# An audio tower on one core: v evicted by ScalarE with its bias from a bfloat16 matmul, and two reorderings in the second stage

## The chip, the core and the metric

One kernel runs on one core of a Trainium2 chip: TensorE (PE) does matmuls, VectorE (DVE), ScalarE (ACT) and GpSimd (POOL) elementwise work, SyncE (SP) starts transfers. Each engine works through its own queue in order and waits on semaphores for the others. The metric is the device time of one execution in microseconds (us), lower is better.

## What is computed

Five stages on 32 sequences of 235 positions and 128 features (`P`), all in float32. In short:

```
h = conv tokens(x) + pos
h = h + ssm(layernorm(h))                 # diagonal state space
h = h + gate * (layernorm(h) @ We[idx] + be[idx])   # one of 16 experts per sequence
x3 = layernorm(h)
q = relu(x3 Wq + bq); k = relu(x3 Wk + bk); v = x3 Wv + bv; a = sigmoid(x3 Wa + ba)
s = a_t * s + k_t v_t ;  z = a_t * z + k_t ;  y = (q_t s) / (q_t z + 1e-6)   # scan over time
h = h + y
x4 = layernorm(h); logits = x4 Wswitch + bswitch; the best of 16 experts per token, with a
capacity of 564 tokens each; out = h + (expert(x4) or x4) * probability
```

## The kernel before, in words

The work is cut into 16 units (`U`) of two sequences (`BU`). A first stage (`first`) does convolution, state space and the statistics of its unit. A second stage (`second`) does the rest up to the routing, and it is software-pipelined: in turn `u` it handles the expert matmul and the layer norm of unit `u`, the projections of unit `w = u - 1`, the gated attention of unit `v_ = u - 2`, and the attention output and routing of unit `y = u - 3` (`z = u - 4` for the stores). `stages` runs `first` 16 times, overlaps three turns of both, and then runs `second` alone up to turn 19. A last part sends the tokens, sorted by expert, through the expert matmuls and scatters the results with indirect transfers on GpSimd.

There is no scheduler: the order of each queue is the order in which its function (`second` of each engine) is written, and `need(engine, name, value)` puts a wait on a semaphore in front of the next instruction. Four PSUM pairs of two banks hold everything; `pair[0]` holds the a projection and k (bank 0), q (bank 1) and then, once ScalarE has read these (`q_ready`, `k_ready`), v of the same unit: per sequence two tiles of `VX` = 161 columns (128 of v, 16 logits of the switch, one for the denominator, 16 for the residual's share of the logits).

The scan is solved by doubling. `near_level` (L609) forms 32x32 blocks of k against q, first the diagonal ones (k with q, and k with `qs` = q*a for level 1), then the levels 2, 4, 8, 16; `far_level` (L618) does levels 32 and 64; the cross matmuls (L725) multiply the first tile of k with the second of qs, once level 64 is in. Between levels VectorE multiplies qs (`grow_q`, L1195) and k (`grow_k`, L1201) by products of a (`products`, L1187), and masks the result into `near` (`merge`, L1212); each level adds one to the semaphore `grown`. ScalarE places `near` and the far blocks into `attn` (L891, L897) and the cross block last (L902, `cross_placed`). The matmuls with v (L661, L662, L664) then give numerator and denominator, which VectorE reads from L1256 on (`den`). TensorE's queue at the end of a turn is: levels 32 and 64, ranks (L703 to L708), diagonal matmuls, cross matmuls, transposes of u3t (L732); the next turn begins with the v matmuls and the a projection (L651).

Layer norm 3 of unit `u`: VectorE's statistics (L1216, L1221), ScalarE's log, std3 and rstd (L832 to L837), VectorE's shift (L1322), ScalarE's four u3t (L881), TensorE's transposes, ScalarE's copy to u3 (L907). ScalarE then loads the table for the sigmoid (L843), computes a (L845), loads the other table back (L847), writes the plain rows of unit `z` (L853) and copies h out of PSUM (L864, L865, `h2_ready`), for which VectorE waits with its next statistics.

v is evicted by VectorE at L1367: one addition of the two banks, 128x644, and of the bias row `bvx`, repeated over the four tiles. GpSimd's h2c (L420) reads v, TensorE's a projection of the next turn (L651) waits for it, since it overwrites bank 0. `bvx` itself is completed once, in `gate_read` of the first stage (L1080), just ahead of the copies of `pick` and `gT` (L1081, L1082), for which TensorE waits at L562 of that turn.

## Time and profile before

| | us |
|---|---|
| median of 3 runs | 587.65 |
| lowest, highest | 586.44, 588.78 |
| profiled execution | 589.72 |
| its span | 587.9 |

| engine | busy us | share of the span |
|---|---|---|
| PE, matmul | 430.5 | 73% |
| PE, weight load | 311.0 | 53% |
| DVE | 407.4 | 69% |
| ACT | 271.9 | 46% |
| POOL | 247.2 | 42% |

How to read it: the profiled execution is one execution with the profiler on; the span is from its first to its last instruction. Busy time counts an instruction's whole length, and neighbours on one engine overlap a little, so the start of the next instruction, not the end of this one, says what an instruction costs its engine. A wait is put in brackets behind the row of the instruction that waited. Matmuls in float32 are issued as two instructions each, so x8 in a row can be four matmuls.

### The profile page before, as it was taken

Reading aid. Unit: us, or ns where it says so; the run is one execution under the profiler, and the core shown is the slowest. Engines: PE = TensorE matmul, PEld = TensorE weight load, DVE = VectorE, ACT = ScalarE, POOL = GpSimd, SP = SyncE. Lnnn points to the kernel's source line nnn. Section 1 sums busy time; section 2 is a strip of 40 time slices with the busy share of each in tenths; the row PEclk is TensorE's granted clock in tenths of the full one; section 3 lists DMA queues with packets and bytes.
Section 4 is the critical chain, followed back from the end, with each engine's and each line's share of the span. In section 5 each row is a group of like instructions: output and inputs, shape, how many; then the busy total and the mean of one; then the engine's idle time right before and its main releaser. Section 6 shows DMA issues by size and latency. Waiting matters only on the chain.

```text
span 587.9 us, 14379 instructions
## 1 busy us (share of the span) xinstructions
PE 430.5 (73%) x5226; PEld 311.0 (53%) x5226; DVE 407.4 (69%) x1573; ACT 271.9 (46%) x617; POOL 247.2 (42%) x369
## 2 busy tenths in 40 slices
PE   1889999999997488878888888888874557545200
PEld 1666666656654156656666666666653437445100
DVE  6957676666765338999999999899988409535410
ACT  1222433324234277778788888788873323111000
POOL 4001011020040122345666566666444426777773
PEclk9989999999999679989999999999997679855555
DMA  5042121121210000011111111111000046111000
GB/s 176 18 161 89 45 89 47 51 84 46 66 42 1 9 11 11 13 44 45 45 39 40 39 37 38 31 39 31 26 25 25 22 128 221 44 39 34 11 20 1
DMA packets 26727, 29.15 MB, mean 50 GB/s; under 512 B 5287, under 2 KB 21269, under 8 KB 26400
## 3 DMA queue, kind: packets, MB, share of 16 engines
q1 hardware_dynamic: 21872, 23.37, 12.8%
q0 software_dynamic: 4352, 4.47, 2.9%
q8 instruction: 42, 0.69, 0.5%
q10 hardware_dynamic: 432, 0.38, 0.2%
q14 instruction: 29, 0.24, 0.1%
HBM read 15.06 MB, written 17.69 MB: 56 GB/s over the span
## 4 chain that ended last, share of the span: by engine, by line
PE 32%; DVE 27%; ACT 13%; POOL 13%; issue 12%; DMA 2%; DVEq 0%; POOLq 0%; SPq 0%
POOL out L467 11%; PE pair L509 4%; DVE k L1201 3%; PE pair L609 3%; PE pair L562 3%; PE pair L569 3%; ACT u3t L881 3%; DVE qs L1195 3%; DVE state L1140 3%; PE pair L581 2%; PE pair L651 2%; PE pair L661 2%; DVE ln_stats L1216 2%; PE pair L573 2%; DVE pay L1271 2%
## 5 line engine op out<-in xcount | busy, mean ns | idle before, releaser
L452 POOL DMA_INDIRECT slots<-pay,slot x64 | 67.2, 1050 | 22.3 <-issue 14.6
L395 POOL TENSOR_TENSOR qs<-xin 128x248 f32<-128x248 f32 x16 | 13.0, 814 | 136.2 <-DMA xin<-in_x 136.2
L467 POOL DMA_INDIRECT out<-res,u x56 | 54.9, 981 | 29.1 <-issue 16.8
L609 PEld LDWEIGHTS pair<-qs,k 128*32 128x32 f32 x2560 | 30.7, 114 | 52.6 <-DVE near L1212 40.3
L651 PE MATMUL pair<-u,wqka 128*128 128x470 f32 x96 | 51.1, 617 | 1.9 <-issue 1.0
L609 PE MATMUL pair<-qs,k 128*32 128x32 f32 x2560 | 40.1, 201 | 16.3 <-DVE near L1212 15.7
L407 POOL TENSOR_SCALAR h<-h,gbias 128x235 f32<-128x235 f32 x32 | 31.0, 970 | 34.9 <-DMA wsel<-in_we 34.9
L761 PE MATMUL pair<-wexp_c,ut 128*128 128x128 f32 x128 | 25.0, 357 | 26.9 <-DVE res L1388 26.9
L1388 DVE SCALAR_TENSOR_TENSOR res<-pair,u 128x128 f32<-128x128 f32 x56 | 15.8, 344 | 40.5 <-DMA out<-res,u 24.0
L1195 DVE TENSOR_TENSOR qs<-qs,prod 128x256 f32<-128x256 f32 x96 | 37.9, 395 | 7.5 <-PE pair L609 5.1
L420 POOL TENSOR_TENSOR h2c<-v,std 128x64 f32<-128x64 f32 x16 | 4.7, 292 | 88.3 <-DVE v L1367 77.3
L503 PE MATMUL pair<-xin,plain 128*128 128x236 f32 x128 | 31.4, 393 | 12.3 <-DVE plain L1006 12.3
L1201 DVE TENSOR_TENSOR k<-k,prod 128x256 f32<-128x256 f32 x96 | 38.6, 402 | 0.0
L761 PEld LDWEIGHTS pair<-wexp_c,ut 128*128 128x128 f32 x128 | 21.8, 258 | 30.6 <-issue 26.5
L800 ACT ACTIVATE sq<-pair 128x470 f32<-128x470 f32 x16 | 9.0, 563 | 61.1 <-PE pair L557 61.1
L618 PE MATMUL pair<-qs,k 128*32 128x32 f32 (+1 forms) x384 | 18.6, 211 | 21.2 <-DVE k L1201 15.6
L503 PEld LDWEIGHTS pair<-xin,plain 128*128 128x128 f32 x128 | 26.1, 207 | 14.2 <-DVE plain L1006 12.3
L516 PE MATMUL pair<-qs,wconv 128*128 128x234 f32 x128 | 33.1, 364 | 0.0
L509 PEld LDWEIGHTS pair<-qs,wconv 128*128 128x128 f32 x128 | 25.5, 199 | 13.3 <-issue 12.2
L509 PE MATMUL pair<-qs,wconv 128*128 128x236 f32 x128 | 32.0, 376 | 0.0
L881 ACT ACTIVATE u3t<-h,ln_shift,ln_rstd 128x128 f32<-128x128 f32 x64 | 26.4, 482 | 10.8 <-DVE ln_shift L1322 10.8
L516 PEld LDWEIGHTS pair<-qs,wconv 128*128 128x128 f32 x128 | 24.4, 191 | 12.6 <-issue 11.9
(247 smaller groups left out, 1219.1 us busy)
## 6 DMA issues: line engine op xcount, KB each, us to landing
slots<-empty SPq DMA_DIRECT2D x12, 393.0 KB, 3.5
xin<-in_x SPq DMA_DIRECT2D x15, 248.0 KB, 2.8
u<-slots SPq DMA_DIRECT2D x14, 262.0 KB, 4.0
wsel<-in_we SPq DMA_DIRECT2D x32, 64.0 KB, 2.9
out<-plain SPq DMA_DIRECT2D x16, 128.0 KB
out<-plain SPq DMA_DIRECT2D x16, 107.0 KB
wexp<-in_wexp SPq DMA_DIRECT2D x1, 1024.0 KB, 4.8
bexp<-in_bexp SPq DMA_DIRECT2D x1, 1024.0 KB, 6.8
```

The lines of the kernel that those rows point to most:

```text
L407: pool.tensor_scalar(own, own, gbias[:, at:at + 1], None, ALU.add)
L452: pool.indirect_dma_start(out=slots, out_offset=bass.IndirectOffsetOnAxis(ap=slot[zp][:, m:m + 1], axis=0), in_=pay[zp][:, m, :], in_offse ...
L467: pool.indirect_dma_start(out=out, out_offset=bass.IndirectOffsetOnAxis(ap=rows[e][:, m, P + 2:P + 3].bitcast(I32), axis=0), in_=res[e % R ...
L503: mm = pe.matmul(psD[:, 0:BU * LE].rearrange("p (b t) -> p b t", b=BU), wdiff[:, j, :], xin[par][:, :, 1, 2 * j:2 * j + LE], start=(j == 0 ...
L509: mm = pe.matmul(psA[:, 0:BU * LE].rearrange("p (b t) -> p b t", b=BU), wconv[:, 2 * j, :], sums[par][:, 0, :, 2 * j:2 * j + LE], start=(j ...
L516: mm = pe.matmul(psO[:, 0:BU * LO].rearrange("p (b t) -> p b t", b=BU), wconv[:, 2 * j + 1, :], sums[par][:, 1, :, 2 * j:2 * j + LO], star ...
L609: mm = pe.matmul(near_at(n, b)[32 * g:32 * g + 32, m * 32:m * 32 + 32], kk[:, at:at + 32], qq[:, at:at + 32], start=True, stop=True)
L651: pe.matmul(two(bk[bank][:, 0:W]), wqka[:, i, :], u3[wp][:, :, 0:L], start=True, stop=True)\
L761: mm = pe.matmul(bk[6 + e % 2][:, m * P:(m + 1) * P], ut[e % 2][:, m, :], wexp_c[:, e, :], start=True, stop=True)
L881: nm = act.activation(u3t[:, m, :], by_token(u)[:, m, :], ACT.Identity, scale=ln[0]["rstd"][:, m:m + 1], bias=ln[0]["shift"][:, m:m + 1])
L1195: tt(qr, qr, tl.to_broadcast(shape), ALU.mult)
L1201: last = tt(kl, kl, tr.to_broadcast(shape), ALU.mult)
```

## The change

Four edits. (1) VectorE's addition L1367 is taken out; ScalarE copies the two banks to v instead, as the last step of its turn, behind the copy to u3 and ahead of the table load of the next turn. (2) The bias comes into PSUM by a matmul ahead of the v matmuls of each bank: all-ones weights against `bvp`, a bfloat16 tile of 2 x 161 columns that is zero but for the rows 0, 32 and 64, which hold the bias row split in three bfloat16 parts; the v matmuls then accumulate. `bvp` is cleared by one more memset on GpSimd and filled by ten VectorE operations in `gate_read`, between the copies of `bvx` and `pick`. (3) On VectorE the shift of layer norm 3 moves ahead of the logits, the merge of level 16 and the maximum. (4) On TensorE the cross matmuls move ahead of the diagonal ones, and with them their wait for `grown`.

```diff
+        bvr = sb("bvr", [P, 2, VX])
+        bvp = sb("bvp", [P, TPB, VX], BF16)
...
+            pool.memset(bvp[:, :, :], 0.0).then_inc(s["pads_ready"], 1)
...
                     for half in (1, 0):
                         if half == 0:
                             need(pe, "k_ready", w + 1)
+                        pe.matmul(bk[half][:, 0:TPB * VX], ones_bf[:, :], bvp[:, :, :].rearrange("p t f -> p (t f)"),
+                                  start=True, stop=False, skip_group_check=True)
                         for t in range(TPB):
                             mm = pe.matmul(bk[half][:, t * VX:(t + 1) * VX],
-                                           u3[wp][:, half, t * TILE:(t + 1) * TILE], wvx[:, :], start=True, stop=True)
+                                           u3[wp][:, half, t * TILE:(t + 1) * TILE], wvx[:, :],
+                                           start=False, stop=(t == TPB - 1), skip_group_check=True)
                     mm.then_inc(s["v_mm"], 1)
...
                 gate(1, u - GATE_2)
+                if live(v_):
+                    need(pe, "grown", v_ * LV + 7)
+                    for b in range(BU):
+                        mm = pe.matmul(far_ps[:, 1, b * P:(b + 1) * P], kf[:, b * LP:b * LP + TILE],
+                                       qs[vp][:, b * LP + TILE:(b + 1) * LP], start=True, stop=True)
+                    mm.then_inc(s["lv128"], 1)
                 if live(w):
                     need(pe, "qs_ready", w + 1)
...
                         near_level(1, b, kw, qs[wp]).then_inc(s["lv1"], 1)
-                if live(v_):
-                    need(pe, "grown", v_ * LV + 7)
-                    for b in range(BU):
-                        mm = pe.matmul(far_ps[:, 1, b * P:(b + 1) * P], kf[:, b * LP:b * LP + TILE],
-                                       qs[vp][:, b * LP + TILE:(b + 1) * LP], start=True, stop=True)
-                    mm.then_inc(s["lv128"], 1)
...
                     act.copy(u3[par][:, :, :].rearrange("p b t -> p (b t)"), bk[6]).then_inc(s["u3_ready"], 1)
+                if live(w):
+                    need(act, "v_mm", w + 1)
+                    need(act, "h2c_ready", w - 1)
+                    act.copy(v[wp][:, :, :].rearrange("p (b t) f -> p b (t f)", b=BU),
+                             pair[0][:, :, 0:TPB * VX]).then_inc(s["v_ready"], 1)
...
-                        dve.tensor_copy(bvx[:, P:P + E], ps[:, 3 * E:4 * E]).then_inc(s["fold_dve"], 1)
+                        then(dve.tensor_copy(bvx[:, P:P + E], ps[:, 3 * E:4 * E]))
+                        hi, mid, lo = bvp[0:1, 0, :], bvp[32:33, 0, :], bvp[64:65, 0, :]
+                        dve.tensor_copy(hi, bvx[0:1, :])
+                        dve.tensor_copy(mid, bvx[32:33, :])
+                        then(dve.tensor_copy(lo, bvx[64:65, :]))
+                        dve.tensor_tensor(bvr[32:33, 0, :], bvx[32:33, :], mid, ALU.subtract)
+                        then(dve.tensor_tensor(bvr[64:65, 0, :], bvx[64:65, :], lo, ALU.subtract))
+                        dve.tensor_copy(mid, bvr[32:33, 0, :])
+                        then(dve.tensor_copy(lo, bvr[64:65, 0, :]))
+                        then(dve.tensor_tensor(bvr[64:65, 1, :], bvr[64:65, 0, :], lo, ALU.subtract))
+                        then(dve.tensor_copy(lo, bvr[64:65, 1, :]))
+                        dve.tensor_copy(bvp[:, 1, :], bvp[:, 0, :]).then_inc(s["fold_dve"], 1)
...
                 grow_k(4, 16)
-                if live(y):
-                    after(y, 3)
-                    step(tt(r["logit"][:, :, :], r["scaled"][:, :, :], per_expert(bswitch[:, :]), ALU.add))
-                merge(4, 16)
-                if live(y):
-                    after(y, 4)
-                    step(dve.tensor_reduce(r0["top"][:, :], r["logit"][:, :, :], AX_X, ALU.max))
                 if live(u):
...
                     stt(ln[0]["shift"][:, :], ln[0]["agg"][:, :, 0], -1.0, ln[0]["rstd"][:, :], ALU.mult, ALU.mult)\
                         .then_inc(s["shift3"], 1)
+                if live(y):
+                    after(y, 3)
+                    step(tt(r["logit"][:, :, :], r["scaled"][:, :, :], per_expert(bswitch[:, :]), ALU.add))
+                merge(4, 16)
+                if live(y):
+                    after(y, 4)
+                    step(dve.tensor_reduce(r0["top"][:, :], r["logit"][:, :, :], AX_X, ALU.max))
...
-                if live(w):
-                    need(dve, "v_mm", w + 1)
-                    need(dve, "h2c_ready", w - 1)
-                    tt(v[wp][:, :, :].rearrange("p (b t) f -> p b t f", b=BU),
-                       pair[0][:, :, 0:TPB * VX].rearrange("p b (t f) -> p b t f", t=TPB),
-                       bvx[:, :].rearrange("p (x o f) -> p x o f", x=1, o=1).to_broadcast([P, BU, TPB, VX]), ALU.add)\
-                        .then_inc(s["v_ready"], 1)
```

In the order of TensorE's queue, end of one turn of the second stage, before (names: `pair` are the PSUM banks, number left out):

```order
420 L609 MATMUL pair<-q,k 32x32 x8
421 L609 MATMUL pair<-qs,k 32x32 x8
422 L609 MATMUL pair<-q,k 32x32 x8
423 L609 MATMUL pair<-qs,k 32x32 x8
424 L725 MATMUL pair<-qs,k 128x128 x2
425 L732 MATMUL pair<-cst,u3t 128x128 x4
426 L661 MATMUL pair<-v,attn 128x145
427 L662 MATMUL pair<-v,attn 128x145
428 L664 MATMUL pair<-v,attn 128x145
```

and the same place of the change, where line numbers are its own:

```order
440 L714 MATMUL pair<-seen,ones_bf 128x64 x4
441 L722 MATMUL pair<-qs,k 128x128 x2
442 L612 MATMUL pair<-q,k 32x32 x8
443 L612 MATMUL pair<-qs,k 32x32 x8
444 L612 MATMUL pair<-q,k 32x32 x8
445 L612 MATMUL pair<-qs,k 32x32 x8
446 L738 MATMUL pair<-cst,u3t 128x128 x4
447 L664 MATMUL pair<-v,attn 128x145
448 L665 MATMUL pair<-v,attn 128x145
449 L667 MATMUL pair<-v,attn 128x145
```

The two cross matmuls (128x128, L725, now L722) stand ahead of the 32 diagonal ones (32x32), right behind the ranks; transposes and AV matmuls follow as before.

ScalarE's queue at the turn from one unit to the next, in the change:

```order
219 L897 COPY attn<-near 32x2x2x32 x4
220 L903 COPY attn<-pair 32x2x2x32 x2
221 L903 COPY attn<-pair 64x2x2x64
222 L908 COPY attn<-pair 128x2x128
223 L913 COPY u<-pair 128x512
224 L917 COPY v<-pair 128x644
225 L849 ACT_TABLE_LOAD
226 L851 ACTIVATE a<-pair,cols 128x2x235
227 L853 ACT_TABLE_LOAD
```

Here the copy v (L917) is new, between the copy to u3 and the table load; the other rows stood in this order before.

```order
511 L1217 TENSOR_TENSOR qs<-qs,prod 128x16x16
512 L1331 TENSOR_TENSOR r_scaled<-r_raw,ln_rstd 128x64
513 L1223 TENSOR_TENSOR k<-k,prod 128x16x16
514 L1337 SCALAR_TENSOR_TENSOR ln_shift<-ln_agg,ln_rstd 128x4
515 L1341 TENSOR_TENSOR r_logit<-r_scaled,bswitch 128x64
516 L1234 COPY_PREDICATED near<-cst,pair 128x128
517 L1345 TENSOR_REDUCE r_top<-r_logit 128x4
518 L1349 TENSOR_TENSOR r_shifted<-r_logit,r_top 128x64
```

This is VectorE's queue around the shift in the change: the shift (L1337, before L1322) now stands three places further ahead, before logit, merge and maximum.

## Rows read from the trace of the kernel before

**Rows 1.** Page, part 1: busy us, share of span, instructions
```profile
PE 430.5 (73%) x5226; PEld 311.0 (53%) x5226; DVE 407.4 (69%) x1573; ACT 271.9 (46%) x617; POOL 247.2 (42%) x369
```

**Rows 2.** Windows: PE, PEld, DVE, ACT, POOL busy us; clock; DMA
```profile
310.00:325.00 15.00, 12.89 (x278) 9.69 (x278) 14.31 (x70) 12.42 (x31) 9.04 (x15) 1.00 0.15 39
```

**Rows 3.** Source line 1367: ns min/median/max, first and last start
```profile
L1367 DVE TENSOR_TENSOR v<-pair,bvx x16: 796/798/822, 216.2 to 441.6; 128x644 f32<-128x644 f32 x16
```

**Rows 4.** Chain of waits, 290 to 322 us: start us, us, what
```profile
292.68 0.64 PE pair L725 x4
...
308.37 0.28 ACT attn L902
308.65 0.25 issue
...
313.40 1.65 ACT plain L853 x4
...
318.67 0.14 DVE r_logit L1313
...
319.06 0.16 DVE ln_shift L1322
```

**Rows 5.** Timeline, 146 to 157 us: start us, us, engine, line, operation [idle before]
```profile
150.48 0.85 POOL L395 TENSOR_TENSOR qs<-xin 128x248 f32<-128x248 f32 x1 [8.83 <-DMA xin<-in_x]
150.68 0.68 DVE L1078 COPY wvx<-wswitch_c 128x16 f32<-128x16 f32 x1
...
151.52 0.15 DVE L1082 COPY gT<-pair 16x16 f32<-16x16 f32 x1
...
151.82 1.03 PE L562 MATMUL pair<-state,ssm_out 128*128 128x470 f32 x2 [1.17 <-DVE gT L1082]
```

**Rows 6.** Timeline, 0 to 18 us, GpSimd's first sum
```profile
6.00 0.70 POOL L395 TENSOR_TENSOR qs<-xin 128x248 f32<-128x248 f32 x1 [0.75 <-DMA xin<-in_x]
```

**Rows 7.** Timeline of VectorE, 320 to 336 us
```profile
320.12 0.41 DVE L1201 TENSOR_TENSOR k<-k,prod 128x256 f32<-128x256 f32 x1
...
321.59 0.28 DVE L1201 TENSOR_TENSOR k<-k,prod 128x128 f32<-128x128 f32 x1
...
321.88 0.80 DVE L1367 TENSOR_TENSOR v<-pair,bvx 128x644 f32<-128x644 f32 x1
322.60 0.16 DVE L1373 TENSOR_TENSOR pay<-ln_rstd,pay 128x4 f32<-128x4 f32 x1
...
323.07 0.28 DVE L1235 TENSOR_TENSOR near<-pair,cst 128x128 f32<-128x128 f32 x1
```

**Rows 8.** Timeline of ScalarE, 320 to 336 us
```profile
323.40 0.59 ACT L907 COPY u<-pair 128x512 f32<-128x512 f32 x1
324.01 1.28 ACT L843 ACT_TABLE_LOAD   x1
326.20 0.65 ACT L845 ACTIVATE a<-pair,cols 128x470 f32<-128x470 f32 x1 [0.91 <-PE pair L651]
```

**Rows 9.** Timeline of TensorE, 320 to 336 us
```profile
321.32 0.28 PE L708 MATMUL pair<-seen,ones_bf 128*128 128x64 bf16 x4
321.52 0.33 PE L609 MATMUL pair<-q,k 128*32 128x32 f32 x16
...
322.22 0.71 PE L725 MATMUL pair<-qs,k 128*128 128x128 f32 x4
322.76 0.60 PE L732 MATMUL pair<-cst,u3t 128*128 128x128 f32 x4
323.65 0.49 PE L661 MATMUL pair<-v,attn 128*128 128x145 f32 x2 [0.29 <-ACT attn L902]
...
332.58 1.36 PE L689 MATMUL pair<-wvx,u 128*128 128x161 f32 x8
334.24 0.45 PE L618 MATMUL pair<-qs,k 128*32 128x32 f32 x16 [0.30 <-DVE near L1212]
```

**Rows 10.** Timeline of GpSimd, 320 to 336 us
```profile
325.06 0.90 POOL L407 TENSOR_SCALAR h<-h,gbias 128x235 f32<-128x235 f32 x1 [2.00 <-DMA wsel<-in_we]
```

More of the change, by code:

```diff
@@ L71 @@
 WB_IN = 16 * 11
-PADS = 2 * 3 + 13
+PADS = 2 * 3 + 14
 R_STEPS = 11
@@ L1310, in second @@
                 grow_k(4, 16)
+                if live(u):
+                    need(dve, "rstd3", u + 1)
+                    need(dve, "agg3", u + 1)
+                    stt(ln[0]["shift"][:, :], ln[0]["agg"][:, :, 0], -1.0, ln[0]["rstd"][:, :], ALU.mult, ALU.mult)\
+                        .then_inc(s["shift3"], 1)
                 if live(y):
@@ L1317, in second @@
                     step(dve.tensor_reduce(r0["top"][:, :], r["logit"][:, :, :], AX_X, ALU.max))
-                if live(u):
-                    need(dve, "rstd3", u + 1)
-                    need(dve, "agg3", u + 1)
-                    stt(ln[0]["shift"][:, :], ln[0]["agg"][:, :, 0], -1.0, ln[0]["rstd"][:, :], ALU.mult, ALU.mult)\
-                        .then_inc(s["shift3"], 1)
                 if live(y):
```

## The prediction

> **What bounds the kernel now.** I read the page first. By shares VectorE (69%) and TensorE (73%) lead [rows 1]. I then cut the span into stretches: a first stage, a second stage of overlapped units, and a tail of indirect stores on GpSimd, which nothing here touches and which starts when the second stage has delivered. In the second stage VectorE is busy 14.31 of 15 us and TensorE 12.89, ScalarE 12.42 [rows 2]. The v eviction runs 16 times, from 216.2 to 441.6 us: (441.6 - 216.2) / 15 = 15.03 us per unit of two batches [rows 3]. VectorE thus looks like the wall, and the v eviction, 0.80 us each, like a weight worth lifting off it.
>
> The chain of waits says otherwise. In no stretch of the second stage that I asked for does line 1367 stand on it. What alternates there are two arms which meet at the attention-value (AV) matmuls, line 661. The ScalarE arm: shift (L1322), u3t, the copies into attn, the cross copy L902, 0.25 us until the AV matmul starts [rows 4]. The TensorE arm: the multiply of k by level 32, far matmuls, ranks, diagonal matmuls L609, cross L725, transposes L732, AV; in the row at 292.68 cross lies on the chain itself. After AV and the a projection the chain goes through ScalarE again: sigmoid, table load, plain (1.65 us), h copies, back to VectorE's statistics and the shift. VectorE is full, but of work that mostly sits where it would wait anyway.
>
> **Part 1, the bias prepared (once).** In gate_read of the first stage, between the copies L1080 and L1082, stand ten new VectorE operations, and the copy of bvx now is waited for. TensorE's L562 is waiting for gT, L1082 (1.17 us), so this chain lies fully on the path; the first stage is a recurrence which gives nothing back [rows 5]. Operations of 161 columns: between 0.28 us for 128 and 0.41 us for 256 columns [rows 7], about 0.31; if the next does not depend on it, 0.08 less (0.80 long, next one 0.72 later). Five are waited for by their successor: 5 x 0.33 = 1.65. Five are not: 5 x 0.23 = 1.15. The wait behind bvx adds 0.1. Sum 2.9, and I take **+3.0**. Below: if the seven casts take the 0.15 of the 16-column copy L1082 (0.17 where waited for, 0.08 where not), 1.8. Above: L1078, a copy within SBUF, took 0.68 us and ended as GpSimd's L395 ended; GpSimd's next addition follows at once, so 0.5 more, twice: 3.9.
> The Trainium skill (SBUF — State Buffer, Who interferes with whom) has VectorE operations with two SBUF inputs, and those in a two-port mode, blocked until a GpSimd operation ends; the trace agrees (0.68 against 0.15). By that rule alone this term would be about 3.4.
> One more memset on GpSimd costs nothing: GpSimd idles 0.75 us for xin ahead of its first sums [rows 6]; without that cover its own length would be added, some 0.3 us, once.
>
> **Part 2, v on ScalarE, bias by matmul (per unit).** Gone from VectorE: 0.72 us, start to start. Added to ScalarE: a copy of 644 columns; u3 of 512 takes 0.59 (0.61 to the next), so about 0.72 by its slope, and at most the 0.80 of VectorE. It stands between the u3 copy and the table load of the sigmoid, where a (L845) waits 0.91 us for TensorE [rows 8]: hidden, with 0.2 to spare, as long as the u3 copy starts when it does now. Queued behind it are table load, a, the second table load, plain and the h copies. On TensorE two bfloat16 matmuls of 322 columns; eight passes of 161 float32 columns take 1.36 us, 0.17 each; I take 0.15 to 0.17 for each, bounds 0.03 (64 columns) and 0.34. The following L618 waits 0.30 us for VectorE [rows 9]: hidden. GpSimd gets v about 2 us later, for h2c; behind it stands scaling of weights, which waits 2.00 us for wsel, and whose result TensorE needs a unit later: nothing [rows 10].
>
> **Part 3, shift before the logits.** The shift starts 0.39 us earlier (318.67 instead of 319.06 in [rows 4]) and with it the whole ScalarE arm. But the TensorE arm is only 0.29 us behind: transposes end at 322.76 + 0.60 = 323.36, AV starts at 323.65 [rows 9]. So alone this gives at most 0.29.
>
> **Part 4, cross before diagonal.** The diagonal matmuls need qs, ready when ranks end at 321.52. The cross matmuls need the level-64 product of k, which VectorE starts at 321.59 and which takes 0.28: 321.87, plus 0.25 for the weights after a wait: 322.12. TensorE takes its queue in order, so it stands 0.60 us with diagonal matmuls ready behind. Then cross 0.54, diagonal 0.70, transposes 0.60: 323.96 instead of 323.36, and AV at 323.96 instead of 323.65: **+0.31 us**, in spite of the early shift. VectorE, without v, reaches the diagonal product L1235 at 323.07 - 0.72 = 322.35, and finds the diagonal matmuls finished at 322.12 + 0.54 + 0.70 = 323.36: it waits about 1.0 us [rows 7, 9]. The 0.72 that left is idle time now. On ScalarE the u3 copy waits for the transposes, 323.96 instead of 323.40; then 0.61, v 0.72, table 1.30: a at 326.59 instead of 326.20, **+0.39**. So the cover of part 2 is gone just through part 4. Between the two I take +0.36 per unit, for 15 units with both kinds of matmuls: **+5.4**. Bounds: with weights loaded during the wait 0.31 - 0.25 = 0.06 per unit, 0.9; with v at 0.80 and both bias matmuls uncovered 0.39 + 0.08 + 0.30 = 0.77 per unit, 11.5.
>
> **Sum.** 3.0 + 5.4 = +8.4 us. The profiled execution took 589.72 us (span 587.9); it gives 598.1. It lies 2.1 above the median 587.65 of the runs shown, and against that I predict 587.65 + 8.4 = **596.0 us**. Own bounds of the case: 1.8 + 0.9 and 3.9 + 11.5, so 590.4 to 603.1.
>
> **Rivals.**
> A. *VectorE is the wall after all: faster.* Each microsecond taken from it shortens the unit. For it: 14.31 of 15 us. Against: L1367 never on the chain. It decides if both arms, with the new order, stay shorter than VectorE's own 14.3 - 0.7 us per unit. Price: 16 x -0.72 = -11.5, with setup +3.0: 579.2 us. The Trainium skill (Perfetto Trace Analysis, Identifying the Most-Contended Engine, and Optimizing Scalar/DVE Operations) advises to optimise the busiest engine first, and to offload a saturated VectorE to ScalarE; by that rule the change gains as A has it. Chance 0.09.
> B. *The unit keeps its length.* TensorE's wait for the level-64 product is made good by the earlier shift and by an earlier VectorE, and only the setup remains: +3.0, 590.7 us. For it: every slack is of 0.2 to 0.3 us, within what I can add up. Against: the 0.60 us of standing is longer than all of them. Chance 0.20.
> C. *ScalarE becomes the bound.* The v copy from two banks costs over 0.8, so that a, tables and plain shift by 0.7 per unit: 15 x 0.7 + 3.0 = +13.5, 601.2 us. For it: ScalarE is busy 12.42 and goes to 13.1 with waits it cannot drop. Chance 0.10.
> The forecast keeps 0.61.
>
> **How the numbers follow.** About 0.5% (2.9 us) is what a measurement of this kernel can tell from no change. Faster by more: A, less a rest, 0.08. Within: 0.01 of A, 0.12 of B (its 590.7 lies on the edge), 0.03 of the forecast: 0.16. Slower: 0.58 + 0.08 + 0.10 = 0.76. The range leaves out A (0.09), the lowest of B and most of C: 589.3 to 600.5 us.
>
> **What would show it.** Setup: L562 after the preparation starts about 3 us later against the unit grid, nothing else in the first stage moves. Second stage: AV to AV 15.4 instead of 15.03 us; VectorE busy 13.6 of 15, with a new wait of about 1 us of the diagonal product L1257 (was L1235) for matmuls L612; cross matmuls L722 waiting 0.5 to 0.6 us for k; the u3 copy waiting for transposes; a no longer waiting 0.9 us for its projection. Wrong if cross matmuls do not wait (then part 4 fails), if L1257 does not wait (A), or if the unit is 15.0 (B).

## The result, and the profile after

The changed kernel takes **604.04 us** (median of 4 runs, 601.76 to 604.32) against 587.75 us before (4 runs on the same chip): a ratio of 1.027, interval 1.0238 to 1.0302. I had predicted 596.0 and at most 600.5 us. The direction was right; the size was not, and most of the loss came by a way that the prediction did not have: TensorE's granted clock. Ratios here and below leave out executions in the core's slower state, of which there was one (cross_only, 599.02 us), while its median and range include it.

The page of the changed kernel, parts 1 and 2 (busy us and shares; then the granted clock in 40 slices, in tenths of full speed):

```profile
PE 443.2 (74%) x5258; PEld 320.6 (53%) x5258; DVE 399.6 (66%) x1567; ACT 282.8 (47%) x633; POOL 249.7 (41%) x370
...
PEclk9989999999799789889989998999888569766655
```

VectorE is 7.8 us less busy than before [rows 1], ScalarE 10.9 us more. TensorE is 12.7 us busier, though the change gives it 32 short matmuls of 0.14 to 0.15 us each, some 5 us. Digits 7 and 8 stand among the nines more often than before (`PEclk9989999999999679989999999999997679855555`): its matmuls ran longer where the clock was low.

**First stage.** VectorE at the point where the bias is prepared (start, length, line, operation):

```profile
151.50 0.16 DVE L1091 COPY bvx<-pair 128x16 f32<-128x16 f32 x1
151.70 0.45 DVE L1093 CAST bvp<-bvx 1x161 bf16<-1x161 f32 x1
152.16 0.24 DVE L1094 CAST bvp<-bvx 1x161 bf16<-1x161 f32 x1
...
152.69 0.32 DVE L1096 TENSOR_TENSOR bvr<-bvx,bvp 1x161 f32<-1x161 f32 x1
...
154.72 0.15 DVE L1104 COPY gT<-pair 16x16 f32<-16x16 f32 x1
```

and TensorE around it, in the same kernel:

```profile
149.84 0.95 PE L560 MATMUL pair<-h,cst 128*128 128x470 f32 x2
155.02 1.91 PE L565 MATMUL pair<-state,ssm_out 128*128 128x470 f32 x2 [4.22 <-DVE gT L1104]
156.72 1.78 PE L512 MATMUL pair<-qs,wconv 128*128 128x236 f32 x4
158.29 1.77 PE L572 MATMUL pair<-h,cst 128*128 128x470 f32 x2
159.86 0.99 PE L576 MATMUL pair<-sq,cst 128*128 128x470 f32 x1
```

From the y1 matmul of the unit before to this one, 14.94 us pass (before: 11.88): the preparation costs 3.06 us. But the step to the following y1 grew too, from 11.11 to 13.93 us, though nothing was added there. L565 takes 1.91 us where it took 1.03 [rows 5], and L572 1.77 against 0.95 for L560, a matmul of the same shape, just before the wait. TensorE had stood 4.22 us; then the granted clock was at its lower level, 1.2 instead of 2.4 GHz, and over 150 to 165 us it was 0.77 of full speed on average (1.00 before).

**Second stage.** Two units of TensorE, first one at full clock, then one in which the clock falls:

```profile
315.64 0.68 PE L621 MATMUL pair<-qs,k 128*64 128x64 f32 x8 [0.98 <-DVE k L1223]
...
316.98 0.71 PE L722 MATMUL pair<-qs,k 128*128 128x128 f32 x4 [0.34 <-DVE k L1223]
...
318.32 0.66 PE L738 MATMUL pair<-cst,u3t 128*128 128x128 f32 x4
318.81 0.41 PE L664 MATMUL pair<-v,attn 128*128 128x145 f32 x2
...
360.86 0.68 PE L621 MATMUL pair<-qs,k 128*64 128x64 f32 x8 [0.98 <-DVE k L1223]
...
362.21 0.96 PE L722 MATMUL pair<-qs,k 128*128 128x128 f32 x4 [0.34 <-DVE k L1223]
...
364.11 1.12 PE L738 MATMUL pair<-cst,u3t 128*128 128x128 f32 x4
365.02 0.69 PE L664 MATMUL pair<-v,attn 128*128 128x145 f32 x2
```

The waits are the same, 0.98 us for k ahead of the level-64 matmuls (it was there before, under L618) and 0.34 us ahead of the cross matmuls (new). In the second unit all that follows takes up to 1.7 times as long, until the clock is back. A unit without a fall mostly takes 15.07 us (before about 14.90), one with a fall about 16.5. In the kernel before, the first of the two waits is the same:

```profile
320.59 0.68 PE L618 MATMUL pair<-qs,k 128*64 128x64 f32 x8 [0.98 <-DVE k L1201]
```

The other was one of 0.29 us ahead of the AV matmuls [rows 9], which is gone in the change. So the second wait now ends 1.3 us behind the first (315.64 to 316.98) instead of 3.1 (320.59 to 323.65).

VectorE and ScalarE in the first of these units:

```profile
315.71 0.69 DVE L1376 TENSOR_TENSOR qs<-q,a 128x512 f32<-128x512 f32 x1
...
316.64 0.29 DVE L1223 TENSOR_TENSOR k<-k,prod 128x128 f32<-128x128 f32 x1
...
318.45 0.29 DVE L1257 TENSOR_TENSOR near<-pair,cst 128x128 f32<-128x128 f32 x1 [0.95 <-PE pair L612]
```

```profile
319.01 0.59 ACT L913 COPY u<-pair 128x512 f32<-128x512 f32 x1 [0.91 <-PE pair L738]
319.49 0.70 ACT L917 COPY v<-pair 128x644 f32<-128x644 f32 x1
320.21 1.28 ACT L849 ACT_TABLE_LOAD   x1
321.51 0.65 ACT L851 ACTIVATE a<-pair,cols 128x470 f32<-128x470 f32 x1
```

VectorE now has a wait of 0.95 us at L1257, more than the 0.72 us that left it. The v copy takes 0.70 us, and `a` starts with no wait; before it waited 0.91 us [rows 8].

To weigh the two causes I cut out the same work in each kernel, the thirteen units from the first to the fourteenth denominator operation. The windows' columns are those of [rows 2]; the first number behind the window is its length, 0.98 and 0.94 are the mean granted clock. Before, then after:

```profile
233.10:430.70 197.60, 168.09 (x3573) 125.67 (x3572) 186.70 (x901) 157.49 (x387) 113.64 (x185) 0.98 0.13 35
```

```profile
238.20:445.30 207.10, 178.50 (x3599) 135.32 (x3599) 178.44 (x889) 167.28 (x401) 118.08 (x184) 0.94 0.13 33
```

By the clock records of the trace, 6.8 us of the first window and 23.9 us of the second are at half clock. TensorE is not idle for longer in the second: 29.5 us (197.60 - 168.09) before, 28.6 after. What the change moved is where its waits lie. Of the 14.1 us between the spans (602.0 and 587.9), 9.5 lie in this window and 5.9 at the preparation and in the step behind it; the rest of the program gives 1.3 back.

### The profile page after: what moved, and what is told of

It reads as the page before. It is cut to its first block, busy times and chain, and to the rows that moved or that the text cites. A ratio compares the mean times of both kernels' runs of the same rounds, so it can differ in the third digit from the quotient of the medians.

```text
span 602.0 us, 14454 instructions
## 1 busy us (share of the span) xinstructions
PE 443.2 (74%) x5258; PEld 320.6 (53%) x5258; DVE 399.6 (66%) x1567; ACT 282.8 (47%) x633; POOL 249.7 (41%) x370
## 4 chain that ended last, share of the span: by engine, by line
PE 31%; DVE 28%; ACT 13%; POOL 12%; issue 12%; DMA 2%; DVEq 0%; POOLq 0%; SPq 0%
POOL out L470 10%; PE pair L512 4%; DVE k L1223 3%; PE pair L565 3%; PE pair L572 3%; PE pair L612 3%; ACT plain L859 3%; DVE state L1162 3%; DVE qs L1217 3%; PE pair L584 2%; DVE ln_stats L1238 2%; PE pair L722 2%; PE pair L738 2%; ACT L853 2%; PE pair L576 2%
## 5 line engine op out<-in xcount | busy, mean ns | idle before, releaser
L455 POOL DMA_INDIRECT slots<-pay,slot x64 | 70.9, 1108 | 23.0 <-issue 14.6
L1217 DVE TENSOR_TENSOR qs<-qs,prod 128x256 f32<-128x256 f32 x96 | 39.9, 416 | 6.5 <-PE pair L612 4.7
L806 ACT ACTIVATE sq<-pair 128x470 f32<-128x470 f32 x16 | 9.0, 563 | 61.3 <-PE pair L560 61.3
L506 PEld LDWEIGHTS pair<-xin,plain 128*128 128x128 f32 x128 | 25.4, 202 | 14.1 <-DVE plain L1017 12.3
L810 ACT ACTIVATE sq<-pair 128x470 f32<-128x470 f32 x16 | 9.0, 563 | 48.7 <-PE pair L572 48.7
```

The source lines that it names most:

```text
L455: pool.indirect_dma_start(out=slots, out_offset=bass.IndirectOffsetOnAxis(ap=slot[zp][:, m:m + 1], axis=0), in_=pay[zp][:, m, :], in_offse ...
L506: mm = pe.matmul(psD[:, 0:BU * LE].rearrange("p (b t) -> p b t", b=BU), wdiff[:, j, :], xin[par][:, :, 1, 2 * j:2 * j + LE], start=(j == 0 ...
L1217: tt(qr, qr, tl.to_broadcast(shape), ALU.mult)
```

## The experiments

"13 units" is the length of that window in the profiled execution of each, "half" the time in it at half clock; "y1 steps" are the step with the preparation and the next one. Ratios are against the kernel before on the same chip; the groups of runs were on different chips, where it took 586.31 to 587.75 us, so medians of different groups are compared through their ratios.

| kernel | median (range), us | ratio [95%] | 13 units / half | y1 steps |
|---|---|---|---|---|
| before | 587.75 (586.44-588.78) | | 197.57 / 6.8 | 11.88, 11.11 |
| after | 604.04 (601.76-604.32) | 1.027 [1.0238, 1.0302] | 207.07 / 23.9 | 14.94, 13.93 |
| cross_only | 594.46 (587.99-599.02) | 1.0165 [1.0125, 1.0206] | 197.72 / 6.8 | 11.88, 11.11 |
| diag_first | 593.43 (591.82-594.14) | 1.0126 [1.0097, 1.0155] | 196.09 / 0 | 14.94, 13.86 |
| v_only | 592.54 (591.54-594.07) | 1.0101 [1.0072, 1.013] | 195.51 / 0 | 14.94, 12.58 |
| shift_only | 588.56 (587.36-591.46) | 1.0031 [1.0011, 1.0051] | 198.06 / 6.8 | 11.88, 11.10 |
| delay_long | 592.03 (590.95-594.01) | 1.01 [1.0072, 1.0128] | 195.43 / 0 | 14.86, 13.91 |
| delay_short | 589.53 (588.49-591.58) | 1.004 [1.0023, 1.0058] | 196.04 / 3.4 | 12.92, 11.10 |
| spread | 598.04 (595.74-599.73) | 1.0189 [1.0156, 1.0223] | 203.72 / 13.7 | 11.88, 11.10 |
| spread_diag | 589.98 (586.61-592.13) | 1.0055 [1.0037, 1.0074] | 196.48 / 0 | 11.36, 11.10 |
| fill_second | 594.52 (593.52-595.86) | 1.0138 [1.0108, 1.0169] | 197.94 / 0 | 14.94, 13.90 |
| fill_first | 603.33 (600.91-607.82) | 1.027 [1.0237, 1.0303] | 207.06 / 23.9 | 14.94, 14.84 |
| before_fill | 586.61 (583.84-588.41) | 0.9994 [0.9974, 1.0014] | 195.26 / 0 | 11.88, 11.11 |
| spread_diag_fill | 589.54 (584.53-591.5) | 1.0043 [1.002, 1.0065] | 197.33 / 0 | 11.88, 11.10 |
| fill_first_b | 598.89 (595.48-600.41) | 1.0183 [1.0153, 1.0213] | 202.10 / 10.2 | 14.86, 11.14 |
| fill_both | 591.18 (590.62-595.68) | 1.0073 [1.0044, 1.0101] | 198.01 / 0 | 14.84, 11.14 |
| cross_fill | 584.90 (583.46-586.44) | 0.9957 [0.994, 0.9974] | 195.01 / 0 | 11.88, 11.11 |
| orders_fill | 585.77 (583.28-587.99) | 0.998 [0.9957, 1.0004] | 195.94 / 0 | 11.88, 11.10 |
| cross_look | 593.86 (one run) | | 202.46 / 17.1 | 11.88, 11.11 |

### One part of the change at a time

**cross_only**: the kernel before with the cross matmuls ahead.

```diff
                 gate(1, u - GATE_2)
+                if live(v_):
+                    need(pe, "grown", v_ * LV + 7)
+                    for b in range(BU):
+                        mm = pe.matmul(far_ps[:, 1, b * P:(b + 1) * P], kf[:, b * LP:b * LP + TILE],
+                                       qs[vp][:, b * LP + TILE:(b + 1) * LP], start=True, stop=True)
+                    mm.then_inc(s["lv128"], 1)
                 if live(w):
                     need(pe, "qs_ready", w + 1)
...
-                if live(v_):
-                    need(pe, "grown", v_ * LV + 7)
...
-                    mm.then_inc(s["lv128"], 1)
```


> The kernel before, with the cross matmuls ahead of the diagonal ones and nothing else. Theory (TensorE stands waiting for the level-64 product, its clock then falls to the 1.2 GHz level, and the unit with such a fall is longer): the cross matmuls wait 0.5 to 0.6 us in each unit; units without a fall +0.2 to +0.3 us, 15 of them +3 to +4.5; more falls than before's two between 220 and 450 us, each +1.5 us; together +5 to +10 us, no difference in the first stage. Rival (it is the v copy on ScalarE that costs): within 1 us of the kernel before.

**shift_only**: the kernel before with the shift (`ln_shift`) ahead of `r_logit`, and nothing else.

> The kernel before with the early shift alone. Theory: at most 0.29 us per unit of slack on TensorE's arm, and VectorE's merge comes 0.1 us later, so between -3 and +1 us. Rival (the shift is on the chain in most units, so all of its 0.39 us counts): 15 x 0.39 = -6 us.

**diag_first**: the change with cross matmuls back behind the diagonal ones (the diff above, reversed).

> The whole change without its reordering of cross and diagonal matmuls. Theory: the first stage keeps its loss, 3.1 us of preparation and 2.8 us of half clock, the second stage is as long as before (15.0 us per unit, two falls or so): +6 us against before. Rival (ScalarE's longer turn is the cause): the second stage still loses 8 us, +14 us. Rival (VectorE was the wall): the second stage gains 0.4 us and more per unit, so below before.

**v_only**: diag_first with the shift back behind the logits, so the v eviction and the bias alone.

> v on ScalarE with the bias matmuls and the preparation, both reorderings undone. Theory: as without the cross reordering, +6 us, within 1 us of it, since TensorE's arm and not the shift decides where the attention-value matmuls start. Rival (the early shift is worth its 0.39 us per unit once v is gone from VectorE): 4 to 5 us slower than the run with the early shift.

Cross alone lost 1.65% by its ratio, but its profiled execution was the fastest of its runs and showed units of 14.80 us, shorter than before. So the loss was not in the order of waits as I had worked it out; it came and went between executions of one program. Two steps of the theory I had written down for it failed: the cross matmuls wait 0.34 us, not 0.5 to 0.6, and units without a fall are not longer. diag_first keeps the whole first-stage loss (14.94 us, then 13.86), v_only the preparation but only half of what follows: its next step is 12.58 us, with 3.4 us at half clock instead of 6.8 behind the same wait (4.23 us). Their thirteen units are at full clock, 195.5 and 196.1 us. v on ScalarE alone thus costs nothing per unit and also gains nothing, though VectorE loses 0.72 us of work. shift_only is 0.3% (1.8 us) slower, outside the -3 to +1 us of my theory.

### Is the first stage's second loss the clock?

**delay_long** (16 copies) and **delay_short** (8): in the kernel before, at the place of the preparation, copies of one element that wait for each other.

```diff
+                        for _ in range(16):
+                            then(dve.tensor_copy(decay[64:65, 0, 0:1], decay[64:65, 0, 0:1]))
```


> The kernel before, with 16 one-element copies on VectorE between the copies of bvx and pick, each waiting for the one before: about 3.0 us of delay once, no other edit (bvx's signal stays where it is). Theory (a TensorE that stands over 4 us in the first stage loses its clock): granted clock half for some 7 us from about 154 us on, and +3.0 + 2.8 = +5.8 us. Rival (only the delay itself counts; the half clock of the changed kernel has another cause, the bfloat16 tile or the memset): +3.0 us and no half clock there.

> The same with 8 copies, about 1.5 us. Theory: TensorE then stands some 2.7 us; whether the clock falls is what this tells; +1.5 us without a fall, +1.5 + 2.8 = +4.3 us with one. Rival (clock has nothing to do with the stand): +1.5 us.

delay_long contains no bias work at all and repeats the changed kernel's picture, line for line of TensorE:

```profile
153.35 1.90 PE L562 MATMUL pair<-state,ssm_out 128*128 128x470 f32 x2 [4.16 <-DVE gT L1084]
155.05 1.78 PE L509 MATMUL pair<-qs,wconv 128*128 128x236 f32 x4
156.62 1.77 PE L569 MATMUL pair<-h,cst 128*128 128x470 f32 x2
```

A delay of 2.98 us once (14.86 - 11.88) costs 2.80 more in the next step (13.91 - 11.11). In delay_short TensorE stands 2.21 us, not the 2.7 I had expected; this delay of 1.04 us costs nothing more there. (Its time is 0.4%, some 2.4 us, above the kernel before, and the 1.3 us over the delay are not explained.) What remained open is whether TensorE's standing does it, or the delay of everything else.

**spread**: the whole change, with the ten operations of the preparation moved out of gate_read, five and five, into the first stage's next two calls ahead of VectorE's `even()`, where VectorE waits. **spread_diag**: the same, with diagonal matmuls first.

```diff
-                        dve.tensor_copy(hi, bvx[0:1, :])
...
+            def prepare(piece):
...
+                if piece == 4:
+                    need(dve, "pads_ready", PADS)
+                    need(dve, "fold_dve", 3)
+                    dve.tensor_copy(hi, bvx[0:1, :])
...
+                if piece == 5:
+                    dve.tensor_copy(mid, bvr[32:33, 0, :])
...
+                prepare(u - GATE_1)
```


> The whole change, with the preparation of the bias parts moved out of the wait of TensorE: half of its operations ahead of the even addition of unit 14, half of unit 15, where VectorE idles 1.5 us for TensorE. Theory: the first stage is as before (both the 3.1 and the 2.8 us come back), the second stage stays as in the change: -5.9 us against the change, about 598 us. Rival (the time lost in the first stage is lost to something else): 603 us.

> The same, and diagonal matmuls first again: v on ScalarE, early shift, spread preparation. Theory: neither loss is left, and VectorE's freed 0.72 us buys nothing since it was not on the chain: within 1.5 us of the kernel before. Rival (VectorE relieved is worth something once nothing else is lost): 3 us or more below the kernel before.

Spread out, the preparation costs nothing: steps of 11.88 and 11.10 us, as before. The change then still loses 1.89%, with 13.7 us of half clock in the thirteen units. Its median is the 598 us expected, but not quite by the theory: the second stage did not stay as it was, its thirteen units are 3.4 us shorter than in the change. With diagonal first as well the loss is 0.55%, 3.1 us by the medians, where I had expected at most 1.5; its profiled execution does not show it (span 586.6, thirteen units 196.48 at full clock).

### TensorE's waits filled

Four kernels with matmuls that compute nothing (bfloat16, ones by ones, into unused columns of a PSUM bank), put ahead of waits. They add work and remove none.

```diff
+                if live(v_):
+                    for _ in range(10):
+                        pe.matmul(far_ps[:, 1, 320:448], ones_bf[:, :], ones_bf[:, :], start=True, stop=True,
+                                  skip_group_check=True)
                 level(6, 64)
...
+                    for _ in range(4):
+                        pe.matmul(far_ps[:, 1, 320:448], ones_bf[:, :], ones_bf[:, :], start=True, stop=True,
+                                  skip_group_check=True)
                     need(pe, "grown", v_ * LV + 7)
```
(before_fill and spread_diag_fill have 2 in place of the 4.)

> The whole change, with matmuls that compute nothing (bfloat16, 128 columns, ones by ones, into unused columns of a PSUM bank) put where TensorE stands in each unit of the second stage: 10 ahead of the level-64 matmuls (wait of 0.98 us) and 4 ahead of the cross matmuls (wait of 0.34 us). They need nothing and cost about 0.06 us each at full clock, so they end inside the waits. Theory (the short stands of TensorE in its own queue are what lets the granted clock fall, and a fall costs 1.4 to 1.5 us of a unit): half-clock stretches between the first and the last unit fall from 23.8 us to under 7 us, nearly all units are 15.07 us, the first stage keeps its fall at 154 us; 604.0 becomes 596 to 599 us. Rival (the falls come from something else, for example how much work TensorE had in the whole unit, or from the new float-free bias matmuls): falls stay, units of 16.5 us stay, 603 to 606 us. Rival 2 (the fillers delay the real matmuls): units without a fall grow by 0.1 us or more, over 605 us.

> The whole change, with 52 such matmuls put in the first stage alone, once, where TensorE stands 4.22 us for gT while the bias is prepared (about 3 us of work at full clock). Theory: the half clock of 6.8 us at 154 us goes away, the second y1 matmul after the preparation is late by 3.3 us against before instead of 6.1, and the time is 2.8 us less than the change, 601.2; the second stage keeps its falls. Rival (the fall follows from the delay of all other engines, not from TensorE standing): the fall stays, no gain, 604.

> The kernel before, with 10 such matmuls ahead of the level-64 matmuls and 2 ahead of the cross matmuls in each unit. If its falls inside the second stage (6.8 us of half clock in the profile, about 1.0 to 1.4 us each time) are of the same cause, they go away: 585 to 586.5 against 587.7 us. Rival: the few falls there are of another cause, or the fillers lie in the way of real matmuls: 587.5 to 590.

> The change with its bias prepared in spread pieces and with the old order of cross and diagonal matmuls (589.98 against 586.92 of before when it was run), with the same 10 and 2 matmuls. In its profile no fall was left between the units, so the theory gives little: 587.5 to 590, and the time scatters less over executions than its 586.6 to 592.1. If it stays at +3 us with a narrow scatter, the rest of its cost is not of the clock.

TensorE in a unit of fill_second:

```profile
322.90 0.73 PE L704 MATMUL pair<-ones_bf 128*128 128x128 bf16 x10
323.96 0.68 PE L621 MATMUL pair<-qs,k 128*64 128x64 f32 x8 [0.32 <-DVE k L1230]
...
324.80 0.39 PE L725 MATMUL pair<-ones_bf 128*128 128x128 bf16 x4
325.29 0.71 PE L729 MATMUL pair<-qs,k 128*128 128x128 f32 x4
```

The real matmuls start as long after each other as they did (323.96 to 325.29, before the filling 315.64 to 316.98), none of the thirteen units shows a fall, they are 15.07 us, and the kernel is **9.5 us faster** by the medians (604.04 to 594.52; 7.8 by the ratios) with more work in it. That is 1.5 us below the lower end of what I had expected of the theory, 596. Two executions have the second stage without this filling, after and fill_first, and both show 23.9 us at half clock in thirteen units of 207.1 us; two have it, fill_second and fill_both, and both show none in 198.0.

spread_diag_fill failed its theory: it scatters over 7.0 us, not less than the 5.5 without filling, and it is still 0.43% slower than the kernel before. Its thirteen units have no fall and are 2.07 us longer than those of before_fill (197.33 against 195.26).

fill_first had its matmuls one unit too late, where TensorE does not stand; there 52 of them took 3.07 us, and the time is that of the change (ratio 1.027). fill_first_b has them in the right unit.

```diff
+                    for _ in range(52 if u == GATE_1 + 3 else 0):
+                        pe.matmul(psA[:, 0:P], ones_bf[:, :], ones_bf[:, :], start=True, stop=True,
+                                  skip_group_check=True)
                     need(pe, "gate_read", sum(GATE_1 + piece < u for piece in (0, 2, 3)))
```


> The run before this one put its 52 matmuls one unit too late, where TensorE does not stand; there they took 3.07 us, 0.059 us each. Now they stand in the unit whose y1 matmul waits 4.22 us for gT, so they end inside that wait. Theory: the half clock of 6.8 us at 154 us goes away, y1 of the next unit is 3.3 us later than in the kernel before instead of 6.1, and the time is 2.8 us less than that of the change: 601.2 us. Rival (the fall follows from the delay itself or from what other engines do): the fall stays, 604 us.

> The whole change with both fillings, the one of the second stage (594.5 us by itself, ratio 1.0138) and this of the first. Theory: no fall of the clock between 150 and 430 us; what stays of the loss is the preparation (3.1 us) and 0.17 us in each unit (2.5 us): 594.5 - 2.8 = 591.7 us, ratio 1.0085 to 1.010. Rival (something besides clock, preparation and 0.17 per unit): over 593.5.

> The kernel before with its cross matmuls ahead of the diagonal ones (594.5 us when run, ratio 1.0165) and the 10 and 4 matmuls in TensorE's waits. Theory: the order alone costs nothing at full clock, its whole loss is falls of the clock: units of 14.8 us, no fall, ratio 0.998 to 1.002. Rival (my predicted 0.31 us per unit of standing on the path, beside the clock): units of 15.1 us, ratio 1.007 or more.

TensorE of fill_both at the preparation:

```profile
149.23 3.07 PE L565 MATMUL pair<-ones_bf 128*128 128x128 bf16 x52
153.53 1.06 PE L568 MATMUL pair<-state,ssm_out 128*128 128x470 f32 x2 [1.23 <-DVE gT L1114]
154.42 0.96 PE L512 MATMUL pair<-qs,wconv 128*128 128x236 f32 x4
```

gT is as late as in the change (14.84 us for the step), but the y1 matmul takes 1.06 us and the next step 11.14: the fall is gone. So it was TensorE's own standing, not the delay of the others. Alone (fill_first_b) this gained 5.2 us where I had expected 2.8; its second stage also showed fewer falls, 10.2 us instead of 23.9, which I cannot explain. Together the two fillings bring the change to 591.18 us; expected was 591.7 (ratio 1.0073, a little under the 1.0085 to 1.010 expected).

**cross_look** is cross_only once more, and **orders_fill** is cross_fill with the early shift as well.

> The two new orders of the change (cross before diagonal, shift before the logits) with v still on VectorE and its bias as before, and the 10 and 4 matmuls in TensorE's waits. Cross order and filling alone gave 584.9 us, ratio 0.9957, units of 14.80 us. Theory (the two arms meet at AV within 0.3 us of each other, so the shift gains only while ScalarE's arm is the later one): units of 14.7 to 14.8, ratio 0.993 to 0.997. Rival (shift moves VectorE's router later and so ranks and diagonal): units of 14.9 or more, ratio 0.998 or above.

> A second profile of the kernel before with cross first. Its first profiled execution was the fastest of its four (587.99 us, 6.8 us of half clock between the first and the last unit), while the others took 594 to 595. Theory: an execution of 594 us or more shows 17 us or more of half clock there, in units of some 16.3 us. If this one is again near 588 us, it shows again few falls, and the question stays with the filled kernel.

The window of cross_look, and that of cross_fill, which differ by the filling alone:

```profile
232.90:435.40 202.50, 172.19 (x3574) 130.11 (x3573) 187.63 (x900) 157.54 (x388) 114.41 (x185) 0.96 0.13 34
```

```profile
231.90:426.90 195.00, 176.47 (x3755) 133.23 (x3754) 187.49 (x901) 157.37 (x388) 116.58 (x185) 1.00 0.14 35
```

The same program that once ran in 587.99 us with 6.8 us of half clock ran here in 593.86 us with 17.1. Filled, it takes 584.90 us and is **faster than the kernel before by 0.43%** (interval 0.26 to 0.6; I had expected a ratio of 0.998 to 1.002): the best version of all. Filling alone (before_fill) brings no gain that can be measured, though its profile shows no fall in the thirteen units; its interval (0.9974 to 1.0014) just touches that of cross_fill (0.994 to 0.9974). The early shift on top did not help: the theory I had written down for orders_fill (units of 14.7 to 14.8) failed, its units are 14.87, on the rival's side, while the intervals of the two overlap.

## Why the prediction was wrong

**The sum, after the runs.** By medians, 604.04 - 594.52 = 9.5 us are falls in the second stage, 594.52 - 591.18 = 3.3 us the fall in the first, and 3.7 us are left (591.18 against 587.49 beside it). By the ratios, each against the kernel before on its own chip, it is 7.8, 3.8 and 4.3 us; the first two carry some 2.5 us of uncertainty each, and the windows of the profiles give 9.1 for the first. What is left should be the preparation, 3.06, and 2.7 for the thirteen units at full clock (198.01 - 195.26), less the 2.3 us that the kernel before itself loses to falls there (197.57 - 195.26): 3.5 us. That this comes so near is in part luck, as before_fill, with these falls gone, was only 0.7 us below the kernel before by the medians. The price of half clock is alike in every pair: (207.07 - 198.01) / 23.9 = 0.38 us lost for each microsecond at half clock in the change, (202.46 - 195.01) / 17.1 = 0.44 in cross_look, (197.57 - 195.26) / 6.8 = 0.34 in the kernel before.

**What bounds the kernel: right.** The two arms that meet at the AV matmuls set the unit, VectorE does not: v_only, with 0.72 us per unit less on VectorE, has 195.51 us for thirteen units, and delay_long, whose second stage is the kernel before at full clock, 195.43. Rival A and the Trainium skill's advice (Perfetto Trace Analysis, Identifying the Most-Contended Engine) to start with the busiest engine would have led astray; here VectorE's 14.31 of 15 us [rows 2] was work that sat in waits.

**Part 1: its size right, its consequence missed.** Predicted +3.0, measured 3.06. Casts took 0.24 and subtractions 0.32, and one cast 0.45; it ran beside GpSimd's addition L399, 151.44 to 152.05. The sum was helped by luck: the five operations that are waited for took 1.53 us instead of 1.65, the other five 1.41 instead of 1.15. But under "what would show it" I wrote that nothing else in the first stage moves. I had priced the delay and not asked what TensorE does after standing 4.22 us where it had stood 1.17 [rows 5]. This step failed, by 2.8 to 3.3 us.

**Part 2: its sizes right.** The copy takes 0.70 us (0.72 predicted), bias matmuls 0.15 us each, start to start; alone it is hidden (v_only), and with both reorderings its cover is gone, as part 4 said: `a` no longer waits.

**Part 3: sign wrong, small.** "At most 0.29 us" of gain was +0.04 us of loss per unit in diag_first against v_only (0.58 / 13) and +0.07 in orders_fill against cross_fill (0.93 / 13). Which of the router's operations behind the shift carries it was not tested.

**Part 4: the term was mis-sized, and its nature was another.** I took +0.36 per unit from a wait of 0.60 us. Measured in the units at full clock: the cross matmuls start 0.34 us after VectorE starts the last multiply of k (316.64 to 316.98), where I had put 0.28 + 0.25. The weights do not load during the wait, as my lower bound had it: their row begins with the matmul's, and the four rows take 0.64 us up to the diagonal matmuls where they took 0.54 before.

```profile
316.98 0.52 PEld L722 LDWEIGHTS pair<-qs,k 128*128 128x128 f32 x4 [0.46 <-DVE k L1223]
```

```profile
317.62 0.33 PE L612 MATMUL pair<-q,k 128*32 128x32 f32 x16
```

So the 0.25 us that I had added for the weights are 0.05 ahead of the cross matmuls and 0.10 within them. Cross first alone costs nothing (195.01 us against 195.26), and the chain of cross_fill shows it on the path without harm:

```profile
319.23 0.29 DVE k L1208
319.52 0.04 issue
319.57 0.71 PE pair L723 x4
320.28 0.69 PE pair L609 x50
320.97 0.59 PE pair L739 x4
321.56 0.25 PE pair L661 x2
```

The whole change costs 198.01 - 195.26 = 2.7 us at full clock, 0.21 per unit; on 15 units that is 3.1 where I had 5.4. Nor is cross first the main part of it: v and the early shift without it (spread_diag_fill) already cost 2.07, cross and shift without v (orders_fill) 0.7. Without filling the cost of v is smaller still, 195.51 in v_only against 195.43 in delay_long, so part of it may belong to v and filling together; the runs do not separate the two. In fill_both one sees the v copy itself on the chain, between the transposes and the table load:

```profile
327.37 0.60 PE pair L748 x4
...
328.47 0.70 ACT v L927
329.19 1.22 ACT L859
```

**The missing term.** At full clock my +8.4 us would have been too much, not too little: 3.06 + 3.1 = 6.2. What the sum lacked is the clock, 9.5 + 3.3 us by the medians: the step that failed is that every matmul was costed at full clock. The profile before did show falls, 6.8 us in the thirteen units, one of them 1.1 us behind a wait of 0.98 us (it begins at 366.6 us), the other behind waits of 1.12 and 0.47 us (254.0); I took a mean clock of 0.98 for full speed. The change gave TensorE no more idle time, but put a second wait (0.34 us ahead of cross) close behind the first, and the time at half clock became 3.5 times as long. That this placing is the reason is argued, not shown: one of the six falls of the change, at 301.1 us, begins in a unit whose cross matmuls did not wait, and six units have both waits and no fall. The Trainium skill (TensorE: Matmul & The Clock Gate, A second HAM failure mode: psum-queue depth-cycling) describes a kernel whose TensorE idles shortly but often between groups of matmuls, so that its clock swings between the two levels; the traces agree (half clock for 23.9 us with the waits open, for 0 with 10 and 4 matmuls in them), and I should have weighed that rule as a rival.

**Of the signs I had named,** right were VectorE's 13.6 us of 15 (13.58 in the window 313 to 328), the new wait at L1257 (0.95 for 1.0), the u3 copy waiting for the transposes, `a` without wait. Wrong were the unit (15.4 predicted; 15.07 without a fall, 15.93 on average) and the wait ahead of cross (0.34, not 0.5 to 0.6). Rival B's 590.7 us stands near fill_both, by offsetting errors: it had no cost per unit and no clock.

**What stays open.** Which wait turns into a fall. The wait of 0.98 us stands in every unit of the change, and six of the thirteen units have a fall; one program had 6.8 us of it in one execution and 17.1 in another. diag_first and v_only have the 0.98 us wait in every unit and no fall at all in the thirteen. In the first stage the runs show that TensorE's own standing lets the clock fall: the same delay with TensorE kept at work has no fall. In the second stage they show that 14 matmuls in its two waits remove the falls, and what a fall costs. Filling one wait alone, or adding the same matmuls where TensorE does not stand, was not run, so more work in each unit, wherever it stands, remains a rival to filled waits. Nor do the runs show how many falls a given order will have, so the 9.5 us could have been named as a risk, not predicted as a number.

## What to carry to other kernels

When an edit adds or moves a wait in TensorE's queue, price the matmuls behind it twice, at full and at half clock, even if the wait itself is hidden: here cross first alone cost nothing by the chain (cross_fill), and the falls of the whole change cost about 0.7 us per unit. Read the granted clock by stages before costing, and compare units with a fall and without one separately. If an order is better on paper but slower on the chip, put idle matmuls into the wait first: it tells a clock loss from an order loss in one run, and may be worth keeping (cross_fill).

## What the runs showed of the hardware

Added matmuls made a kernel faster: 14 useless ones per unit, 1.1 us of TensorE's time, took 9.5 us off 604 (7.8 by the ratios). A single stand of TensorE of 4.2 us was followed by matmuls of nearly double length: 6.8 us at half clock and a step longer by 2.8 us in the change, in delay_long and in fill_second, 3.4 us and a step longer by 1.5 in v_only. With 52 matmuls in it and 1.23 us of standing left, nothing followed; nor did anything follow a stand of 2.21 us (delay_short). And the clock makes executions of one program differ: in cross_only and cross_look 6.8 us of half clock went with 587.99 us and 17.1 with 593.86. Filling did not always narrow the scatter: cross_fill ranges over 3 us, before_fill over 4.6, spread_diag_fill over 7.
